# Expert 2 computed from packed rows, four search rounds before the sixteen-bit units, and a tanh in place of silu in expert 0's float32 tiles

## What was changed

Expert 2 becomes a packed expert, so its rows are scaled, scattered and loaded back beside expert 1's units, and its outputs are stored and gathered. The first four search rounds move ahead of unit 8, into a bank of their own; the other six stand beside units 8 to 13, and what follows the search moves four to seven units earlier. In units 0 to 7 ScalarE takes tanh(g/2), and VectorE makes (tanh + 1) * g of it, then multiplies by half of the up product. The kept scores, once one product on VectorE, are made on VectorE (scaled) and on GpSimd (plain). The tokens of expert 7 are scaled ahead of a gather that preceded them.

```diff
-PACKED = range(RAW + 1, NEXP - 1)
+PACKED = range(RAW, NEXP - 1)
 PTILES = CAP // P
 PART = (0, 3, 6, PTILES)
+NEEDS = (0, 5, 8, TILES)
+EARLY_ROUNDS = 4
...
-                   H01 H02 V22 H03 O20 D00 V23 D01 G10 O21 G11 O22 M1 D02 O23 X10 X11 Y1 H10 H11 G20 H12 G21 M2 H13
-                   X20 X21 D03 D10 D11 D12""".split()
+                   H01 H02 V22 H03 O20 D00 V23 O21 G10 G11 O22 O23 M1 D01 D02 X10 X11 Y1 H10 D03 G20 G21 H11 M2 H12
+                   c0 X20 X21 H13 c1 D10 c2 D11 c3 D12""".split()
...
-                    H01 R21 H02 Z1 H03 R22 R23 G1 O2 N2 Z2 H10 J00 J01 J02 H11 J03 J04 H12 J05 J10 J11 G2 J12 J13 H13 X20 X21
-                    J14 J15""".split()
+                    H01 R21 H02 Z1 H03 R22 R23 O2 G1 N2 Z2 J00 J01 H10 J02 J03 J04 H11 J05 G2 s0 J10 J11 J12 H12 s1 X20 X21 s2
+                    H13 s3 J13 s4 J14 J15""".split()
...
+            if e == RAW - 1:
+                return RAW, {3: (0,), 4: (1,), 5: (2, 3), 6: (4, 5), 7: (6,), 8: (7,), 9: (8,)}.get(i, ())
...
-            return [r for r in (n - 2 * HK,) if 0 <= r < ROUNDS]
+            return [r for r in (n - 2 * HK + EARLY_ROUNDS,) if EARLY_ROUNDS <= r < ROUNDS]
+
+        def count_bank(r):
+            return bank[5 if r < EARLY_ROUNDS else 7]
...
+            load_weights(3, 1)
+            load_packed(2, 0)
...
-            def next_tokens(e, par):
-
-                if e == RAW:
-                    pool.wait_ge(xs_hi, e * (NCH * EK))
-                    pool.wait_ge(xs_lo, token_halves(e * (NCH * EK)))
-                else:
-                    pool.wait_ge(packed_out[e - 1], 16 * TILES)
-                pool.wait_ge(sB_in[par], 32 if e == RAW else 48)
+            def all_packed(e):
+
+                for c in range(NCH):
+                    pool.wait_ge(*rows_packed(e, c))
+
+            def last_tokens(e, par):
+
+                all_packed(PACKED[-2])
+                pool.wait_ge(sB_in[par], 48)
...
+            G.tensor_tensor(SM[:], SC[:, 1:], keep[:], ALU.mult).then_inc(sm_ready, 1)
+            next_weights(2, 0)
+            special_tokens(2, 0)
             pool.wait_ge(place_ready, 1)
+            scatter_rows(RAW, range(TILES))
...
+                if e == NEXP - 3:
+                    last_tokens(NEXP - 1, 1)
...
+                if is_lean(e, c):
+                    A.activation(sg[:, m % 2, 0:w], hidden_bank(e, i, 0)[:, 0:w], ACT.Tanh, scale=0.5
+                                 ).then_inc(silu_ready, 1)
+                    return
                 A.activation(sg[:, m % 2, 0:w], hidden_bank(e, i, 0)[:, 0:w], ACT.Silu,
-                             scale=1.0 if is_lean(e, c) else 1.0 / (SXS * SW)).then_inc(silu_ready, 1)
+                             scale=1.0 / (SXS * SW)).then_inc(silu_ready, 1)
...
-                for e, at_ in ((0, {18: (0, 3), 20: (3, 5), 21: (5, 7), 22: (7, 9)}),
-                               (1, {25: (0, 2), 26: (2, 3), 29: (3, 4), 30: (4, 5), 31: (5, 6), 32: (6, 7), 33: (7, 9)}),
-                               (2, {34: (0, 1), 35: (1, 3), 36: (3, 4), 37: (4, 5), 40: (5, 6), 41: (6, 7), 42: (7, 8), 43: (8, 9)})):
+                for e, at_ in ((0, {14: (0, 3), 15: (3, 5), 16: (5, 7), 17: (7, 9)}),
+                               (1, {25: (0, 2), 26: (2, 3), 29: (3, 4), 30: (4, 5), 31: (5, 6), 32: (6, 7), 33: (7, 9)})):
...
+                    gate = sg[:, m % 2, 0:w]
+                    V.scalar_tensor_tensor(out=gate, in0=gate, scalar=1.0, in1=hidden_bank(e, i, 0)[:, 0:w],
+                                           op0=ALU.add, op1=ALU.mult).then_inc(gate_read, 1)
+                    dve.wait_ge(u_mm, n + 1)
+                    dve.wait_ge(gate_read, n + 1)
+                    V.scalar_tensor_tensor(out=Tf[:, c, m, 0:w], in0=hidden_bank(e, i, 1)[:, 0:w], scalar=ST_ * SW / 2,
+                                           in1=gate, op0=ALU.mult, op1=ALU.mult).then_inc(t_ready, 1)
+                    return
+                V.scalar_tensor_tensor(out=Tt[:, m % 2, 0:w], in0=hidden_bank(e, i, 1)[:, 0:w],
...
-                if n == 18:
+                if n == 14:
                     take()
                 sums_beside(n)
+                if n == 14:
+                    scaled_scores()
+                if n == 15:
+                    places()
...
-                    for piece in ({8: (0,), 9: (1,), 10: (2, 3), 11: (4, 5)}.get(i, ()) if first else
-                                  (i - 6,) if 6 <= i else ()):
-                        weights_lo(1 - par, piece)
+                if e == 1 and i >= 8:
+                    dve.wait_ge(ew_hi, 5)
+                    weights_lo(0, i - 8)
+                if e == 2 and i < 2:
+                    weights_lo(0, 4 + i)
+                if 2 <= e < NEXP - 1 and i >= 6:
+                    dve.wait_ge(ew_hi, 5 + 2 * (e - 1))
+                    weights_lo(1 - par, i - 6)
                 hidden_lo(e, par, c, m)
-                if n == 21:
-                    places()
+                if n == 16:
+                    special_room()
...
-                            pe.wait_ge((silu_ready, t_ready)[which], n)
+                            pe.wait_ge((gate_read if n < LEAN * HK else silu_ready, t_ready)[which], n)
```

More of the change, by code:

```diff
@@ L348, in vit_tower @@
         g_mm, u_mm, silu_ready, t_ready = sem("g_mm"), sem("u_mm"), sem("silu_ready"), sem("t_ready")
+        gate_read = sem("gate_read")
         h_hi, h_lo, dn_mm, sums_read = sem("h_hi"), sem("h_lo"), sem("dn_mm"), sem("sums_read")
@@ L352, in vit_tower @@
         later_ready, stay_ready, smx_ready = sem("later_ready"), sem("stay_ready"), sem("smx_ready")
-        order_mm, place_ready = sem("order_mm"), sem("place_ready")
+        order_mm, place_ready, room_ready = sem("order_mm"), sem("place_ready"), sem("room_ready")
         spB_in, sp_tokens = sem("spB_in"), sem("sp_tokens")
@@ L356, in vit_tower @@
         row_hi, row_lo = sem("row_hi"), sem("row_lo")
-        packed_out = {e: sem(f"packed_out{e}") for e in PACKED}
+        packed_out = [[sem(f"packed_out{p}{c}") for c in range(NCH)] for p in range(2)]
         packed_in = [[sem(f"packed_in{p}{c}") for c in range(NCH)] for p in range(2)]
         evict_ready = sem("evict_ready")
-        routed_out = {e: sem(f"routed_out{e}") for e in PACKED}
-        routed_in = {e: sem(f"routed_in{e}") for e in PACKED}
+        routed_out = [sem("routed_out0"), sem("routed_out1")]
+        routed_in = sem("routed_in")
         block = ctx.enter_context(nc.Block())
@@ L451, in row_pieces, with rows_packed, sums_stored @@
                 return e + 2, first[i - 5]
-            return (e + 1 if e == RAW else e + 2), first.get(i, ()) if e + 2 in PACKED else ()
+            return (e + 1 if e == RAW else e + 2), first.get(i, ()) if RAW <= e and e + 2 in PACKED else ()
+        def rows_packed(e, c):
+            k = packed_before(e)
+            return packed_out[k % 2][c], 16 * (NEEDS[c + 1] - NEEDS[c]) * (k // 2 + 1)
+        def sums_stored(e):
+            k = packed_before(e)
+            return routed_out[k % 2], 16 * NCH * (k // 2 + 1)
         def row_buffer(e):
@@ L475, in token_pieces @@
                 first = {8: [(1, 0), (1, 1)], 9: [(1, 2), (1, 3)]}
[L476 to L479, removed]
+                return ({2: [(0, 4), (0, 5)]} if e else first).get(i, [])
             return [(1, i - 4)] if e == NEXP - 2 and 4 <= i <= 9 else []
@@ L617, in _ @@
                 sp.dma_start(routed[e][CAP:T, :], evicted[:, PTILES - 1, :]).then_inc(zeros_out, 16)
[L618 to L621, removed]
             def load_scores(e, par):
-                if e > RAW:
-                    sp.wait_ge(xs_ready, NCH)
+                sp.wait_ge(rows_ready, 1)
+                sp.dma_start(score_rows.rearrange("e (s n) -> s e n", n=P), rows[0:TILES * NEXP, 1, :]
+                             ).then_inc(rows_out, 16)
+                sp.wait_ge(rows_out, 64)
+                sp.wait_ge(xs_ready, NCH)
                 sp.dma_start(sB[:, par, NSP:], score_rows[e:e + 1, :].to_broadcast([P, T])).then_inc(sB_in[par], 16)
@@ L631, in load_packed @@
             def load_packed(e, par):
-                sp.wait_ge(packed_out[e], 16 * TILES)
                 sp.wait_ge(u_mm, (e - 1) * NCH * HK)
                 for c in range(NCH):
+                    sp.wait_ge(*rows_packed(e, c))
                     a, b = PART[c] * P, PART[c + 1] * P
@@ L647, in store_routed @@
                 sp.dma_start(routed[e][a * P:b * P, :].rearrange("(i p) d -> p i d", p=P), evicted[:, a:b, :]
-                             ).then_inc(routed_out[e], 16)
-            load_scores(2, 0)
+                             ).then_inc(sums_stored(e)[0], 16)
+            load_weights(3, 1)
+            load_packed(2, 0)
             load_scores(NEXP - 1, 1)
[L652 to L655, removed]
+            for e in range(2, NEXP):
                 if e + 2 < NEXP:
@@ L749, in scatter_rows @@
```

(71 more changed lines are left out.)

34 lines of the change are left out of this document (7 added, 27 removed).

## The computation

```python
scores = softmax(xt @ wg)                          # 1216 tokens x 8 experts
top_scores, sel = top_k(scores.T, 1024)            # each expert's own 1024 tokens
routed = xt[sel.reshape(-1)] * top_scores.reshape(-1, 1)
routed = routed.reshape(8, 1024, 256)
h = silu(routed @ w1) * (routed @ w3)              # 256 -> 512 for each expert
out = zeros_like(xt).at[token_idx].add(h @ w2)     # 512 -> 256, summed over the experts
```

## Where the time went without the edit

| what | value |
| --- | --- |
| median of the runs | 436.02 us |
| profiled execution, its own time / its span | 434.12 us / 432.3 us |
| PE / DVE / ACT / POOL busy | 403.1 / 291.4 / 204.3 / 154.1 us |
| PE busy, 100 to 120, 120 to 140, 140 to 160 us | 18.41, 19.01, 18.04 of 20 us |
| PE busy, 160 to 180, 180 to 200, 200 to 220 us | 17.02, 17.51, 17.14 of 20 us |
| PE busy, 220 to 360 us | 139.75 of 140 us |
| PE busy, 360 to 380 us | 17.86 of 20 us |
| DVE busy, 140 to 160 us | 11.28 of 20 us |
| GpSimd scales expert 2's tokens | 6.92 us, from 207.10 us on |
| the chain of waits at the end | expert 6's nine gathers from 407.65 us, their landing until 426.1 us, seven sums |

### One profiled run, no edit

How to read it: one execution, slowest core, us unless ns; L and a number is a source line. 1 busy time by engine, 2 the same in 40 slices (tenths; PEclk the granted TensorE clock), 3 DMA queues, 4 the chain that set the end, 5 groups by cost and what they waited for, 6 DMA issues and landing times.

```text
span 432.3 us, 7735 instructions
## 1 busy us (share of the span) xinstructions
PE 403.1 (93%) x2889; PEld 284.8 (66%) x2889; DVE 291.4 (67%) x665; ACT 204.3 (47%) x410; POOL 154.1 (36%) x160
## 2 busy tenths in 40 slices
PE   6969999998998898898799999999999998999995
PEld 5856667574585574566367677786786785586764
DVE  4878687986777648976987787646544458654454
ACT  5555654455234634422346635637634542843420
POOL 1262300300222403023617646106383287084282
PEclk9989999998999799999999999999999999999999
DMA  8913000000004006001442839039279163154155
GB/s 269 411 41 147 1 2 2 1 2 0 0 2 161 24 2 213 5 2 62 198 146 98 146 101 291 38 123 256 74 181 225 51 108 61 39 96 75 45 71 149
DMA packets 35954, 42.30 MB, mean 98 GB/s; under 512 B 20126, under 2 KB 29950, under 8 KB 34766
## 3 DMA queue, kind: packets, MB, share of 16 engines
q1 hardware_dynamic: 28974, 32.38, 24.1%
q0 software_dynamic: 6944, 9.44, 11.0%
HBM read 26.86 MB, written 10.76 MB: 87 GB/s over the span
## 4 chain that ended last, share of the span: by engine, by line
PE 60%; DVE 14%; issue 9%; POOL 7%; ACT 5%; DMA 3%; POOLq 0%; DVEq 0%; SPq 0%; ACTq 0%
PE bank L1450 15%; PE bank L1452 14%; PE bank L1451 14%; POOL front L761 6%; PE bank L1629 4%; PE bank L1767 3%; PE bank L1552 3%; DVE stats L1041 2%; DVE front_weights L1240 2%; DMA front<-routed,front 2%; DVE front L1232 2%; PE bank L1721 1%; ACT Y L940 1%; PE bank L1795 1%; DVE front L1033 1%
## 5 line engine op out<-in xcount | busy, mean ns | idle before, releaser
L1232 DVE SCALAR_TENSOR_TENSOR front<-bank,front 128x384 f32<-128x384 f32 (+2 forms) x88 | 46.6, 530 | 71.8 <-PE bank L1452 71.5
L850 ACT ACTIVATE front<-bank 128x384 f32<-128x384 f32 (+2 forms) x96 | 44.6, 465 | 74.4 <-PE bank L1452 64.7
L859 ACT ACTIVATE front_weights<-front 128x384 f16<-128x384 f32 (+2 forms) x88 | 44.4, 504 | 72.3 <-DVE front L1232 72.2
L1450 PE MATMUL bank<-front,wh 128*128 128x386 f16 (+2 forms) x240 | 77.3, 322 | 0.8 <-DVE front L1232 0.8
L1452 PE MATMUL bank<-front,wl 128*128 128x386 f16 (+2 forms) x240 | 77.5, 323 | 0.0
L1451 PE MATMUL bank<-front,wh 128*128 128x386 f16 (+2 forms) x240 | 77.4, 322 | 0.0
L761 POOL DMA_INDIRECT front<-routed,front x36 | 57.0, 1582 | 55.7 <-DMA routed<-front 46.0
L1450 PE MATMUL bank<-wh,front_weights 128*128 128x256 f16 x248 | 67.7, 273 | 1.8 <-DVE front L1139 1.2
L1240 DVE TENSOR_TENSOR front_weights<-front,front_weights 128x384 f16<-128x384 f32 (+2 forms) x88 | 53.4, 607 | 22.8 <-ACT front_weights L859 22.8
L1452 PE MATMUL bank<-wh,front_weights 128*128 128x256 f16 x248 | 67.6, 273 | 0.0
L1451 PE MATMUL bank<-wl,front_weights 128*128 128x256 f16 x248 | 67.6, 273 | 0.0
(11 more groups left out here) (242 smaller groups left out, 798.6 us busy)
## 6 DMA issues: line engine op xcount, KB each, us to landing
wst<-w SPq DMA_DIRECT2D x8, 1024.0 KB, 5.1
wst<-w SPq DMA_DIRECT2D x8, 512.0 KB, 6.6
routed<-front SPq DMA_DIRECT2D x8, 384.0 KB, 2.8
front<-xT SPq DMA_DIRECT2D x4, 576.0 KB, 8.0
wst<-wqkv SPq DMA_DIRECT2D x1, 1536.0 KB, 13.2
front<-xT SPq DMA_DIRECT2D x3, 384.0 KB, 5.4
front<-score_rows SPq DMA_DIRECT2D x2, 576.0 KB, 5.1
routed<-front SPq DMA_DIRECT2D x4, 256.0 KB, 2.6
```

The source lines that it names most:

```text
L850: A.activation(sg[:, m % 2, 0:w], hidden_bank(e, i, 0)[:, 0:w], ACT.Silu, scale=1.0 if is_lean(e, c) else 1.0 / (SXS * SW)).then_inc(silu_ ...
L859: A.activation(Hh[:, (par + c) % 2, m, 0:w], Tt[:, m % 2, 0:w], ACT.Copy).then_inc(h_hi, 1)
L1232: V.scalar_tensor_tensor(out=Tf[:, c, m, 0:w] if is_lean(e, c) else Tt[:, m % 2, 0:w], in0=hidden_bank(e, i, 1)[:, 0:w], scalar=ST_ * SW i ...
L1450: mm(out, ah, bh, start=start and i == 0, stop=False, skip_group_check=free)
```

## Measured

New time over old: 0.9902, so faster.

The changed kernel takes 430.96 us (median of 20 runs, 426.88 to 434.27), the kernel before 434.67 us (median of 20 runs, 430.57 to 436.93). The ratio is 0.9902, with a 95% interval of 0.9875 to 0.9929, so the change takes off 3.1 to 5.4 us.

What follows compares the result with a forecast made beforehand. Where the change acts, VectorE was taken to hold back TensorE, which is full from 220 to 360 us. Terms 3.8 + 2.6 + 3.5 + 1 + 1 - 3 gave 8.9 us saved, so 427 us, range 420 to 433.5.

Steps and rivals of the forecast that it cites:

- The ninth tile: Expert 2, while TensorE is full: one of nine tiles removed, 48 products and 12 down products, saves 3.8 us.
- Four rounds taken from beside the units: Four search rounds no longer beside sixteen-bit units: 4 x 0.65, 2.6 us saved.
- Less work beside units 20 to 23: Sums, token scaling and half the weight pieces leave; three units at about 2.6 instead of some 3.8 us save 3.5 us.
- Table loads: Around expert 0, four of five loads of 1.28 us fall away, mostly under TensorE's cover: 1 us saved.
- The early rounds' exposure: Unit 8 waits for the fourth round, a serial chain behind the last scores: 3 us lost.
- Expert 7's tokens: Earlier tokens for expert 7 may fill 1 us of the 2.1 us idle at 360 to 380 us.
- The way to the other side: Expert 2's rows arrive late and TensorE idles 12 us ahead of unit 24: 439 us; no chance of its own given.

Runs made afterwards that it cites:

- second profile of the kernel before: The kernel before, unchanged, profiled once more; its own time was 434.00 us, with no stretch at half clock between unit 0 and unit 95.

## Looking back

### Why the gain came to half of the forecast

The change was forecast to bring 8.9 us, 427 us in all, and brought 3.1 to 5.4 us. The forecast started from 436.02 us, the median of three runs, where twenty gave 434.67 us, so the two totals, 427 and 430.96 us, make the miss look smaller than it is. The main cause of the gain is that expert 2 computes eight tiles in place of nine while TensorE is full: with the ninth tile put back the kernel took 433.62 us, a ratio to the kernel before of 0.9995, and nearly all of the gain was gone. The rest of the change earns 4.8 us between units 8 and 24 and loses 3.5 us ahead of unit 8, and those almost cancel. From the first unit to the last the traces have 4.8 us less gain than forecast: 1.5 us ahead of unit 8, 1.3 us from there to unit 24, 0.7 us in the stretch of the ninth tile and 1.3 us behind it.

Some traces have stretches of about 3.4 us in which TensorE's granted clock is half. They fall at other places in each execution and cost 1.0 to 1.7 us each where they could be compared, so the comparisons below use stretches without one or say what was taken off.

**The ninth tile, forecast at 3.8 us at full effect: right.** Between units 24 and 44 the changed kernel is 3.1 us shorter, and putting the tile back lengthened it by 3.3 us, and the whole from unit 24 to unit 95 by 4.0 us. TensorE is busy for 55.7 of the 56.3 us there in the changed kernel, so there is almost no gap in which the tile could have hidden.

**Four rounds taken from beside the units, forecast at 2.6 us: right.** With the early rounds alone, units 14 to 24 came out 2.7 us shorter once 1.7 us for one half-clock stretch is taken off, an estimate from two traces.

**Less work beside units 20 to 23, forecast at 3.5 us: the relief came, but a new collision gave part of it back.** Units 21 and 22 now stand 1.93 us apart, not 3.64 us. But GpSimd's cast of expert 2's weights, 2.76 us, stood where VectorE waited for TensorE, as in the second profile of the kernel before:

```profile
189.76 2.76 POOL L703 TENSOR_SCALAR wh<-wst 128x3072 f16<-128x3072 f32 x1 [16.62 <-issue]
```

```profile
191.59 0.56 DVE L1232 SCALAR_TENSOR_TENSOR front<-bank,front 128x384 f32<-128x384 f32 x1 [2.41 <-PE bank L1452]
```

It now falls on VectorE's first row of expert 2: 2.77 us in place of 0.48 us, and unit 16 stands 4.55 us behind unit 15. With the cast moved to ScalarE the kernel took 428.25 us (5 runs), ratio 0.9854, and units 14 to 24 took 34.24 us, 1.5 us less than in the changed kernel. That is 6.1 us less than the 40.33 us of the kernel before, as much as this step and the four rounds were forecast to give together, so the collision is what was missing. The forecast looked at what left this stretch and not at what the earlier schedule pulled into it. The Trainium skill, in "SBUF — State Buffer", section "SBUF: two separate sides", says that a VectorE operation with two SBUF inputs and a GpSimd operation that reads SBUF take one shared port pair as an exclusive lock: whichever starts first has it for the whole instruction, and the other blocks. The traces agree on who blocks: the cast reads SBUF and started first, the blocked operation is a low half, which reads two SBUF tensors, and with the cast away the same operation took 0.48 us. They do not agree on how long: beside six GpSimd products in a row, shown below for expert 7's tokens, VectorE waited for all six and not for one instruction, and the measurement decides.

**Table loads, forecast to give 1 us: wrong in sign.** Four loads of 1.28 us did fall away, but the loads lay nearly all in TensorE's cover, while the second VectorE operation of about 0.5 us does not: it stands between a gate product and the next one, which share a bank. With silu on ScalarE again unit 7 follows unit 0 2.15 us sooner than in the changed kernel, and TensorE's 2.1 us of waits for that operation are gone, with 0.9 us for ScalarE in their place. The timed runs lean the same way (429.74 us against 430.96 us) but their intervals overlap, so what tanh costs in the whole is shown by the trace and not yet by the time. The prediction counted the extra 0.5 us as time on VectorE, and not as a longer chain from bank to bank.

**The early rounds' exposure, forecast at 3 us: too much.** TensorE waits 2.9 us for the last float32 gating, which stands behind two rounds on VectorE; in the kernel before there is no such wait. With silu put back this wait is 2.2 us. With the early rounds alone unit 8 follows unit 0 after 55.6 us, with one half-clock stretch in between, against 52.8 us in the kernel before; less 1.0 to 1.7 us for the stretch, the rounds cost an estimated 1.1 to 1.8 us. Rounds and tanh together cost 3.5 us where the forecast had 2 us, 3 us lost to the rounds and 1 us won by the table loads. So its two errors partly cancelled. How the 3.5 us divide rests on that one correction and is not shown to the tenth.

**Expert 7's tokens, forecast at 1 us: the wrong cause.** The idle time at 360 to 380 us was not a wait for late tokens. It is the scaling of those tokens itself, which blocks VectorE. The kernel before, GpSimd and then VectorE:

```profile
359.09 5.94 POOL L708 TENSOR_TENSOR odd_chunk<-y2T,front 128x386 f32<-128x386 f32 x6
```

```profile
359.59 5.87 DVE L1240 TENSOR_TENSOR front_weights<-front,front_weights 128x386 f16<-128x386 f32 x1 [0.59 <-ACT front_weights L859]
```

and the kernel after:

```profile
325.58 5.95 POOL L721 TENSOR_TENSOR odd_chunk<-y2T,front 128x386 f32<-128x386 f32 x6
```

```profile
325.86 6.09 DVE L1279 TENSOR_TENSOR front_weights<-front,front_weights 128x386 f16<-128x386 f32 x1 [0.59 <-ACT front_weights L879]
```

A low half of 0.56 us takes about 6 us beside 6 us of scaling, in both kernels, and TensorE runs out of work for about 2 us. In both kernels the low half ends only after the last of six GpSimd products in a row. VectorE did not get in between them. The change moved this from expert 6 to expert 5 and saved nothing: units 44 to 95 took 0.3 us more.

**The way to the other side did not come about.** It was forecast that expert 2's rows might arrive late and cost 12 us. Unit 24 followed unit 23 after 5.89 us in the changed kernel, which is TensorE's own work there, a unit of 1.93 us and a down product of 36 products at 0.11 us, 4.0 us, and the trace has TensorE busy throughout. So TensorE did not wait for the rows.

### What to carry to other kernels

Where an engine holds back another, ask of each operation that moves what will stand beside it in its new place: here a cast of 2.8 us that cost little where VectorE was idle cost 1.5 us where it fell on VectorE's work. Trading four table loads of 1.28 us on a half-idle engine for an operation of about 0.5 us per unit on the busy one lost 2.15 us here, because that operation stands between two uses of the same bank. And where the clock falls to half for a few microseconds at places that differ from run to run, profile each kernel twice and compare stretches that are free of it: one pair of profiles said 7.6 us from the first unit to the last, the clean pair 4.1 us, where the timed runs say 3.7 to 4.3 us.

### What was not expected of the hardware

A VectorE operation with two inputs in SBUF waited for the whole of a GpSimd stretch beside it: 0.56 us became 5.87 us beside 5.94 us of GpSimd products, and 0.48 us became 2.77 us beside a cast of 2.76 us.

TensorE's granted clock fell to half for 3.4 us at a time, two to six times up to 420 us in each of eight profiled executions, sometimes twice in a row, at other places in two executions of the same kernel. One such stretch between units 7 and 8 cost 1.7 us, two in the float32 units of another execution 1.0 us each.
